# Value products in runs of two and four behind a fourth slot of probabilities, and three subtractions moved to VectorE

## What was changed

- The value products of groups 0 and 1 are issued behind score group 3, those of 2 and 3 behind group 5, those of 4 to 7 behind group 7.
- Probabilities get a fourth slot. Two of its units lie in `rest` and the third in `y1`, buffers that other stages use. The exponentials of group g wait for value product g-4 in place of g-3, and group 3 also waits for the last readers of `rest` and `y1`.
- The low parts of h of units 4, 5 and 6 go from GpSimd to VectorE, behind the copies of value products 0, 1 and 2. VectorE runs the products of all three units ahead of the first copy.

```diff
@@ -57,6 +57,7 @@
 LAST_STEPS = 3
 V_COLS = 32
 RING = 3
+PROB_SLOTS = 4
 STACKS = 2
 X_SLOTS = 3
 REST_SLOTS = 2
@@ -89,6 +90,7 @@
 FF_FIRST, FF_MAX, FF_Y0, FF_Y1 = 0, range(1, 4), 7, 8
 
 FF_SCORES = {0: 4, 1: 5, 2: 6}
+PV_BEHIND = {3: (0, 1), 5: (2, 3), 7: (4, 5, 6, 7)}
 PROJ_CHUNKS = QK_JOBS + 1
 
 SEAM_UNITS = 2
@@ -257,6 +259,15 @@
         def first_bank(u):
             s = next(k for k, units in enumerate(FIRST_SETS) if u in units)
             return first_banks[s % 2][u - FIRST_SETS[s].start]
+
+        def prob_first(g):
+            return rest[:, :, :] if g % PROB_SLOTS == RING else prob[:, g % PROB_SLOTS, 0:2, :]
+
+        def prob_last(g):
+            return y1[:, :, :].rearrange("p t d -> p (t d)") if g % PROB_SLOTS == RING else prob[:, g % PROB_SLOTS, 2, :]
+
+        def prob_unit(g, u):
+            return prob_first(g)[:, u, :] if u < 2 else prob_last(g)
 
         def t_bank(g, u):
             return score_banks[(3 * g + u) % len(score_banks)]
@@ -443,8 +454,8 @@
             def causal(b, groups):
 
                 for g in groups:
-                    first = prob[:, g % RING, 0:2, 0:T].rearrange("p x (i c) -> p x i c", i=2)
-                    last = prob[:, g % RING, 2, :].rearrange("p (x i c) -> p x i c", x=2, i=2)
+                    first = prob_first(g)[:, :, 0:T].rearrange("p x (i c) -> p x i c", i=2)
+                    last = prob_last(g).rearrange("p (x i c) -> p x i c", x=2, i=2)
                     for units, v in ((2, first), (3, last)):
                         pool.wait_ge(exp_done, b * T_UNITS + 3 * g + units)
                         pool.affine_select(out=v, in_=v, compare_op=ALU.is_ge, fill=0.0, base=0,
@@ -486,10 +497,8 @@
                     causal(i, range(g, g + 1))
                     if has_last and g == SCALE_GROUP:
                         second_scale(i - 2)
-                    if has_prev and g - 1 in FF_SCORES:
-                        n = FF_SCORES[g - 1]
-                        h_rests(i - 1, range(n, n + 1))
-                if has_prev:
+                if has_prev:
+                    pool.wait_ge(h_lo_done, (i - 1) * FF_UNITS + FF_Y0)
                     h_rests(i - 1, range(FF_Y0, FF_UNITS))
                 if is_first(i):
                     for n, (units, raw) in enumerate(DOWN_PIECES):
@@ -569,9 +578,13 @@
             def exps(b, g, units=range(3)):
                 for u in units:
                     act.wait_ge(t_full, b * T_UNITS + 3 * g + u + 1)
-                    if u == 0 and g >= RING:
-                        act.wait_ge(pv_full, b * GROUPS + g - RING + 1)
-                    act.activation(prob[:, g % RING, u, :], t_bank(g, u)[:, :], ACT.Exp, scale=SCALE).then_inc(exp_done, 1)
+                    if u == 0 and g >= PROB_SLOTS:
+                        act.wait_ge(pv_full, b * GROUPS + g - PROB_SLOTS + 1)
+                    if u == 0 and g == RING:
+                        act.wait_ge(qk_l_done, min(b + 2, B) * QK_JOBS)
+                        if not is_first(b):
+                            act.wait_ge(yT_full, b)
+                    act.activation(prob_unit(g, u), t_bank(g, u)[:, :], ACT.Exp, scale=SCALE).then_inc(exp_done, 1)
 
             def gate_tanh(b, n):
                 act.wait_ge(gu_full, b * FF_UNITS + n + 1)
@@ -893,9 +906,9 @@
                     pe.wait_ge(causal_done, b * (2 * GROUPS) + 2 * g + t + 1)
                     for j in range(4):
                         if t == 0:
-                            p = prob[:, g % RING, j // 2, :].rearrange("p (i h t) -> p h i t", h=2, t=HALF)[:, j % 2, :, :]
+                            p = prob_unit(g, j // 2).rearrange("p (i h t) -> p h i t", h=2, t=HALF)[:, j % 2, :, :]
                         else:
-                            p = prob[:, g % RING, 2, :].rearrange("p (x i h t) -> p x h i t", x=2, h=2, t=HALF)[:, j // 2, j % 2, :, :]
+                            p = prob_last(g).rearrange("p (x i h t) -> p x h i t", x=2, h=2, t=HALF)[:, j // 2, j % 2, :, :]
                         mm = pe.matmul(bank[V_COLS * j:V_COLS * (j + 1), t * P:T], v_ones[:, t, 2 * g + j // 2, :], p,
                                        start=(t == 0), stop=(t == TT - 1))
                 mm.then_inc(pv_full, 1)
@@ -1050,13 +1063,12 @@
                     qk_job(1, QK_JOBS - 1)
                     pe.wait_ge(stack_loaded, 16 * STACK_LOADS)
                 pe.wait_ge(max_loaded, (i + 1) * (16 * MAX_PARTS))
-                for g in range(GROUPS + 2):
-                    if g < GROUPS:
-                        t_group(i, g)
+                for g in range(GROUPS):
+                    t_group(i, g)
                     if g in FF_SCORES and has_prev:
                         gu_units(i - 1, (FF_SCORES[g],))
-                    if g >= 2:
-                        pv_group(i, g - 2, has_next)
+                    for pv in PV_BEHIND.get(g, ()):
+                        pv_group(i, pv, has_next)
                 if has_next:
                     v_job(i + 1, 0)
                 y_jobs(i, 0)
@@ -1167,6 +1179,11 @@
                 dve.scalar_tensor_tensor(h_full[:, n % RING, :], gate_t[:, n % RING, :], 0.5, ff[n % 2][:, T:2 * T], ALU.mult,
                                          ALU.mult).then_inc(h_done, 1)
 
+            def h_second(b, n):
+                dve.wait_ge(h_hi_done, b * FF_UNITS + n + 1)
+                dve.wait_ge(h_lo_done, b * FF_UNITS + n)
+                dve.tensor_tensor(h_lo[:, n, :], h_full[:, n % RING, :], h_hi[:, n, :].bitcast(F32), ALU.subtract).then_inc(h_lo_done, 1)
+
             def evacuate_pv(b, g):
                 dve.wait_ge(pv_full, b * GROUPS + g + 1)
                 dve.tensor_copy(yv[:, g, :], ybank[g % 2][:, 0:T]).then_inc(yv_done, 1)
@@ -1317,13 +1334,14 @@
                         if n == FF_MAX[0]:
                             router_sum(i - 1, *router_steps)
                 if has_prev:
-                    mlp_unit(i - 1, FF_SCORES[0])
+                    for n in FF_SCORES.values():
+                        mlp_unit(i - 1, n)
                 for g in range(GROUPS):
                     if g == 0 and is_first(i):
                         dve.wait_ge(mlp_w_lo_done, W_GATE_UP - 1)
-                    if has_prev and g + 1 in FF_SCORES:
-                        mlp_unit(i - 1, FF_SCORES[g + 1])
                     evacuate_pv(i, g)
+                    if has_prev and g in FF_SCORES:
+                        h_second(i - 1, FF_SCORES[g])
                     if has_last:
                         if g == 0:
                             second_norm_start(i - 2, *norm2)
```

## The program it belongs to

```python
# attention, per sequence; H = 16 heads of d = 16
q = concat([q1, q2])                  # 32 query heads
k2, v2 = repeat(k, 2), repeat(v, 2)
scores = einsum('bhqd,bhkd->bhqk', q, k2) * scale
p = softmax(where(causal, scores, min))
y = einsum('bhqk,bhkd->bhqd', p, v2)
y1, y2 = y[:, :H], y[:, H:]
y = y1 - sigmoid(x @ Wlam) * y2
x = layernorm(x + y @ Wo)
# feed-forward: shared (1024 wide) and routed (128 wide), both
#   (g * sigmoid(g) * u) @ dw.T  with g = x @ gw.T, u = x @ uw.T
out = layernorm(x + shared + routed * comb_w)
```

## Where the time went without the edit

| what | value |
|---|---|
| time, median of 3 runs | 452.72 us (452.53 to 453.62) |
| the profiled execution's time | 451.22 us |
| its span | 449.5 us |
| TensorE matmul (PE) busy | 418.4 us, 93% |
| VectorE (DVE) busy | 279.3 us, 62% |
| ScalarE (ACT) busy | 237.7 us, 53% |
| GpSimd (POOL) busy | 248.6 us, 55% |
| exponentials, 192 of 128x512 | 608 ns median of one |
| mask instructions, 128 | 675 ns median of one |
| chain of waits that ended last | PE 73%, POOL 11%, DVE 7%, ACT 5%, issue 3%, DMA 1% |
| POOL mask instructions in it | 7% of the span |

### One profiled run, no edit

How to read it: one execution, slowest core, us unless ns; L and a number is a source line. 1 busy time by engine, 2 the same in 40 slices (tenths; PEclk the granted TensorE clock), 3 DMA queues, 4 the chain that set the end, 5 groups by cost and what they waited for, 6 DMA issues and landing times.

```text
span 449.5 us, 10485 instructions
## 1 busy us (share of the span) xinstructions
PE 418.4 (93%) x4074; PEld 340.0 (76%) x4074; DVE 279.3 (62%) x679; ACT 237.7 (53%) x536; POOL 248.6 (55%) x335
## 2 busy tenths in 40 slices
PE   4968859999999999999999999999999999997995
PEld 4853548867998599867998499866999499856995
DVE  3672455836675585846675585846776478747464
ACT  5847535394347725494357735494356822592240
POOL 8756465392557735583566825484566812492152
PEclk9986988999999999999999999999999999999998
DMA  8695902470038102361036112371036210000000
GB/s 293 211 238 158 285 7 62 119 186 3 26 107 188 51 23 78 106 164 48 16 115 174 44 45 64 106 176 48 13 94 150 68 48 1 4 1 26 0 26 23
DMA packets 34753, 40.41 MB, mean 90 GB/s; under 512 B 4240, under 2 KB 28304, under 8 KB 34448
## 3 DMA queue, kind: packets, MB, share of 16 engines
q1 hardware_dynamic: 34704, 39.75, 32.3%
HBM read 27.94 MB, written 11.53 MB: 88 GB/s over the span
## 4 chain that ended last, share of the span: by engine, by line
PE 73%; POOL 11%; DVE 7%; ACT 5%; issue 3%; DMA 1%; POOLq 0%; SPq 0%; DVEq 0%; ACTq 0%
PE ff L744 11%; PE ff L745 10%; PE ff L746 10%; POOL prob L450 7%; PE ring L811 6%; PE ybank L899 5%; PE ybank L744 4%; PE ybank L912 3%; PE ybank L746 3%; PE ybank L745 3%; PE ring L871 3%; PE ring L806 3%; ACT prob L574 2%; PE ring L744 2%; PE ring L875 2%
## 5 line engine op out<-in xcount | busy, mean ns | idle before, releaser
L1136 DVE TENSOR_REDUCE neg_max<-ring 128x2 f32<-128x384 f32 (+3 forms) x154 | 90.0, 637 | 33.8 <-PE ring L811 33.1
L440 POOL TENSOR_TENSOR h_lo<-h_full,h_hi 128x256 fp32r<-128x256 f32 x72 | 52.7, 736 | 100.7 <-ACT h_hi L523 100.7
L450 POOL TENSOR_SCALAR_AFFINE_SELECT prob<-prob 128x512 f32<-128x512 f32 x128 | 82.9, 678 | 11.1 <-ACT prob L574 10.2
L744 PE MATMUL ff<-x1T_hi,wg_lo 128*128 128x256 f32 x288 | 86.1, 299 | 0.0
L574 ACT ACTIVATE prob<-ring 128x512 f32<-128x512 f32 x144 | 78.3, 620 | 6.1 <-PE ring L871 6.1
L745 PE MATMUL ff<-x1T_lo,wg_hi 128*128 128x256 f32 x288 | 80.3, 279 | 0.0
L746 PE MATMUL ff<-x1T_hi,wg_hi 128*128 128x256 f32 x288 | 80.3, 279 | 0.0
L1172 DVE COPY yv<-ybank 128x256 f32<-128x256 f32 x64 | 27.0, 422 | 55.6 <-PE ybank L899 55.1
L899 PE MATMUL ybank<-prob,v_ones 128*32 128x256 f32 (+1 forms) x1024 | 57.1, 339 | 2.0 <-POOL prob L450 1.8
L582 ACT ACTIVATE gate_t<-ff 128x256 f32<-128x256 f32 x72 | 27.6, 384 | 54.7 <-PE ff L746 54.7
L744 PEld LDWEIGHTS ff<-x1T_hi,wg_lo 128*128 128x128 f32 x288 | 54.1, 188 | 3.2 <-issue 1.3
(11 more groups left out here) (194 smaller groups left out, 997.7 us busy)
## 6 DMA issues: line engine op xcount, KB each, us to landing
q_stack<-qk_parts_dram SPq DMA_DIRECT2D x48, 256.0 KB, 4.5
qk_parts_dram<-parts SPq DMA_DIRECT2D x72, 128.0 KB
k_stack<-qk_parts_dram SPq DMA_DIRECT2D x48, 128.0 KB, 4.3
xt_raw<-xT SPq DMA_DIRECT2D x8, 256.0 KB, 2.9
xz<-x SPq DMA_DIRECT2D x8, 256.0 KB, 2.8
out<-xz SPq DMA_DIRECT2D x7, 256.0 KB, 2.2
prob<-w_gu SPq DMA_DIRECT2D x1, 1152.0 KB, 7.6
yv<-w_gu SPq DMA_DIRECT2D x1, 1024.0 KB, 10.0
```

Source lines behind the costliest of these rows:

```text
L440: pool.tensor_tensor(h_lo[:, n, :], h_full[:, n % RING, :], h_hi[:, n, :].bitcast(F32), ALU.subtract).then_inc(h_lo_done, 1)
L450: pool.affine_select(out=v, in_=v, compare_op=ALU.is_ge, fill=0.0, base=0, pattern=[[0, 2], [HALF, 2], [0, 2], [1, HALF]], channel_multipl ...
L744: pe.matmul(o, lhs_lo, rhs_hi, start=first, stop=False)
L1136: dve.tensor_reduce(neg_max[:, columns.start:columns.stop, i], ring[u % RING][:, 0:len(columns) * keys].rearrange("p (h k) -> p h k", k=keys),
```

## On the chip

Run time stayed within half a per cent, down by 0.39%.

The kernel after took 451.70 us (median of 20 runs), the kernel before, run beside it on the same chip, 453.19 us: ratio 0.9961, 95% interval 0.9946 to 0.9976. That is 1.8 us (1.1 to 2.4) less; the ratio is that of the means, and the medians differ by 1.5 us. The profiled executions have spans of 449.5 and 448.2 us.

What follows compares the result with a forecast made beforehand. TensorE was taken as nearly full, with GpSimd close behind. A net gain of 0.5 us over seven iterations, a possible first-iteration loss of 0.3 us and 0.7 us from smaller stalls gave 451.9 us, range 449.6 to 454.0 us.

Steps and rivals of the forecast that it cites:

- cost of 0.75 us an iteration: Second score group of two in a row: TensorE waits for a score bank, 0.35 to 0.4 us, twice an iteration.
- GpSimd's share: Last three value products: GpSimd holds them about 0.55 us an iteration, which goes when it is spared 2.2 us.
- the balance of the runs on TensorE: TensorE: some three switches saved at 0.09 us each, 0.25 us in all, against 0.75 us of added score-bank waits.
- smaller stalls of TensorE: TensorE's stalls by the exponentials go, worth up to 0.2 us an iteration, half of it counted: 0.7 us.
- the copies and low parts on VectorE fit beside TensorE: VectorE: its copies and the moved low parts fit beside TensorE's work, with no time charged.
- the forecast's strongest way to slower: Exponentials starve during each run of products and the run of four waits for copies: 0.3 us more an iteration, 454.2 us.
- The loss of 0.3 us forecast for the first iteration: First iteration, without gate/up units and paced by ScalarE: may lose some 0.3 us.

Runs made afterwards that it cites:

- the runs alone: The kernel after with the low parts of units 4, 5 and 6 given back to GpSimd; 449.49 us, ratio 0.9915.

## Looking back

### Why the prediction was right, and where its sum was not

Forecast were 451.9 us, a gain of 0.8 us; measured was a ratio of 0.9961, a gain of 1.8 us (1.1 to 2.4). The direction and the range held, and most of the terms behind them did not. That the sum still came within 1 us is in part luck: it held a cost of 0.75 us an iteration that is not on the path, and it lacked a delay of 0.57 us an iteration that is. "The stretch" is again the part of an iteration from its first transposed score group to the end of its last value product.

**The main cause.** The end of the stretch is set by GpSimd's last mask. In the middle iteration TensorE goes on to its next job 0.41 or 0.42 us after that mask in the kernel before, in the kernel after, and in five variants with stretches from 16.6 to 19.1 us; the last value product ends 0.48 us after it in all eight iterations of each. The change ends the last mask 0.34 us sooner (16.84 to 16.50 us from the start of the stretch) in each of iterations 2 to 7. Those 2.0 us are the gain, within its interval.

**GpSimd's share was right in kind.** The forecast was that GpSimd holds the last three value products and that 0.55 us an iteration go when it has 2.2 us less to do. With the three low parts moved and the value products left one at a time, the stretch fell from 17.33 to 16.73 us, 0.60 us, and the kernel to 449.19 us (ratio 0.9910). But not 2.2 us were on the path, only the 0.7 us of unit 6's low part, which stood between the scale of the second norm (GpSimd's small instructions on `ln_t`) and group 4's masks; in place of the other two GpSimd idled.

**The step that failed is the balance of the runs on TensorE.** The forecast was that runs save 0.25 us of switches in an iteration and cost 0.75 us of waits at the four score banks. Both are there, and larger than forecast. From the starts of TensorE's matmuls a switch costs 0.2 us a run, not 0.09: the first matmul of a product comes 0.20 us after the last of the scores in place of 0.11, and the way back costs as much again. The waits are 0.19 + 0.27 us in the second score group of each of two pairs, 0.92 us. But TensorE then only reaches the last products early or late, where it waits for the mask anyway, so neither is a term of the sum. With the low parts back on GpSimd and the runs kept, the kernel took 449.49 us (ratio 0.9915), 0.59 us less an iteration. The reason is one I did not name: score group 3 comes ahead of value product 0, so its exponentials and masks start 0.5 us sooner, and GpSimd's 0.61 us of idle time ahead of them goes. The 0.7 us forecast for smaller stalls of TensorE are no term either: the one of 0.21 us in the kernel before, in score group 5 (250.78 to 251.21, where 0.22 is free), lies ahead of the same wait for the last mask.

**The forecast that the copies and low parts on VectorE fit beside TensorE missed what else waits for VectorE.** The low part of unit 4 was put between the first copy and the start of the second norm. The norm's statistics started 1.12 us after the first copy in place of 0.34, and GpSimd's scale, which needs them, waited 0.50 us and started 10.13 us into the stretch in place of the 9.56 us of the runs alone. Most of what the spared low part of unit 6 gave, 0.7 us, went there. With the norm put ahead of that low part and nothing else changed, the kernel took 448.36 us (ratio to before 0.9896), 16.60 us in the stretch. The two gains of 0.6 us don't add up for this reason above all: 0.34 us is what was left, and 0.73 with the better order, where the exponentials of group 7 become the next limit.

A smaller loss is side by side with it. In the kernel after VectorE's low part of unit 4 took 0.85 us beside GpSimd's masks of group 3, of which the second took 0.85 us; alone they take 0.41 and 0.67 us. The Trainium skill (SBUF — State Buffer, section "Who interferes with whom") states that a VectorE instruction with two SBUF inputs contends with a GpSimd instruction that reads SBUF, and that the order of issue decides which of the two is blocked. This trace agrees: the low part has both inputs in SBUF, and the norm's statistics beside masks, with one input, did not stretch (0.74 or 0.75 us for two). With the runs alone the mask took 0.67 us. The other two low parts met GpSimd on its path: beside that of unit 5 the second step of the scale took 0.84 us in place of 0.70, and beside that of unit 6 the second mask of group 4 took 0.84 in place of 0.67. So against the kernel with the runs alone the scale starts 0.58 us later, its second step takes 0.14 us more, the low part of unit 6 (0.68 us from start to start) is gone, and the masks of groups 4 to 7 take 0.21 us more: the last mask ends 0.25 us later, and the low parts on VectorE cost more than they spared.

**The run of four did not wait for its two banks, and the exponentials did not starve.** Both together were the forecast's strongest way to slower. The copies held the third product of the run by less than 0.1 us, and ScalarE idled once in groups 3 to 7, 0.28 us. This held only with the fourth slot: with three, ScalarE waited 0.87 us for a product twice an iteration, started group 3 late as well, and the kernel took 467.27 us.

**The loss of 0.3 us forecast for the first iteration did not show.** Its stretch went from 16.58 to 16.29 us. How much of that is the change is not shown: with the norm put ahead of the low part, which alters nothing in iteration 0, the same stretch took 16.93 us, with the granted clock at 0.50 from its start at 35.5 us to past 43 us, where in the kernel after the mean from 35 to 37 us was 0.81.

### What to carry to other kernels

When two engines run close together, look for the one whose last instruction has a constant distance to the next stage; here that was GpSimd, idle in places and busy for 55% of the span. The constant distance says who is waited for, not why it is late: with three slots it was the same 0.41 us, and there GpSimd's last masks had waited 1.15 us for ScalarE. Before moving work off it, walk its order back from that last instruction to its last idle time: only what stands behind that idle time is worth anything, and two cures for the same stretch don't add up.

Work that is moved to an engine with time to spare should stand behind what others wait for. One subtraction ahead of a norm's statistics cost 0.39 us an iteration of the 0.73 us that the two changes bring together in the better order.

### What the runs showed of the hardware

TensorE's switch between matmuls of 98 rows by 128 columns and those of 128 by 32 costs 0.1 us each way, seen between starts (0.20 in place of 0.11 or 0.09 us). The Trainium skill (TensorEngine Tiling (Array Packing), section "Key Properties") states that a change of the tiling mode drains TensorE; this trace agrees, with 0.1 us. The data type is not the reason: from 128 by 128 to 128 by 32, both f32, the matmuls ahead of value product 0 show the same 0.21 in place of 0.12 us.

A one-off loss hides part of the gain in the profiled execution. In iteration 1 TensorE is idle for 4.00 us before and 4.38 us after while it waits for `xt_lo`, and then starts a job of 12 matmuls. One window of the kernel before, then two of the kernel after; behind the length the busy us (and instructions) of TensorE's matmuls, its weight loads, VectorE, ScalarE and GpSimd, then TensorE's granted clock, the DMA share and GB/s:
```profile
66.00:67.60 1.60, 0.62 (x5) 0.65 (x6) 0.00 (x0) 0.00 (x0) 1.35 (x4) 1.00 0.00 0
66.00:68.00 2.00, 0.89 (x4) 0.92 (x5) 0.00 (x0) 0.00 (x0) 1.75 (x4) 0.74 0.00 0
68.00:70.00 2.00, 2.00 (x11) 1.89 (x11) 0.00 (x0) 0.00 (x0) 0.54 (x2) 0.50 0.04 8
```
In the kernel after the granted clock is 0.50 (1.2 GHz) from the job's first matmul on, with 0.21 us between matmuls; before, the first six came 0.12 us apart (0.20 behind the first) at 2.4 GHz, and the clock fell behind them. ScalarE copies what the job made, and everything behind that copy in its order came later: `x1T_hi`, for which TensorE waits, started at 77.05 in place of 76.53 us. TensorE was idle 1.16 us there, where it had been idle 0.64 us before. From the transpositions of y behind the stretch of iteration 0 to the transposition of the maxima in iteration 1 the kernel after took 28.50 us and the kernel before 27.90. These 0.6 us are a good part of why the spans of the two profiled executions differ by only 1.3 us. Each kernel was profiled once, so whether every execution has this loss is not shown.
